# Loading and the first attention layer as one pipeline, with folded weights

### Which function is being tuned?

```python
x = x + _L0_xattn_ref(_layernorm(x), ctx_1024, W_kv, b_kv, W_q, b_q, W1, b1, W2, b2)

def _L0_xattn_ref(_q, _kv, W_kv, b_kv, W_q, b_q, W1, b1, W2, b2):
    kv = _kv @ W_kv + b_kv
    k, v = jnp.split(kv, 2, axis=-1)
    q = _q @ W_q + b_q
    scores = jnp.einsum('bqh,bkh->bqk', q, k)
    attn = jax.nn.softmax(scores, axis=-1)
    out = jnp.einsum('bqk,bkh->bqh', attn, v)
    hidden = jax.nn.gelu(out @ W1 + b1, approximate=False)
    return hidden @ W2 + b2
```

### What does the change do?

The loading stage and the layer become one function, `opening`. Its work is one list of fills of PSUM, written out without a loop, which all engines walk in the same order. In it the keys and values are no longer computed. W_q and the key half of W_kv are multiplied once into `wm`, so that the queries times `wm` meet the turned context itself; the value half and W1 are multiplied once into `wf`, so that the probabilities meet the context itself and their product goes to `wf`. The biases are folded into columns (`small`, `b1f`), with a term for each query (`cs`) that enters the softmax through the bias of the exponential, and GpSimd adds the bias of W2 to x. The scores of the next batch, and the turning of its probabilities, stand between the fills of the wide product and of the last product of this one. x's first batch and the weights are loaded first, then the rest of x, then the context batch by batch, each with a semaphore of its own, and the turning of the context is spread over the batches. The function `head_projections`, which nothing called, is dropped; it is left out here.

```diff
--- before.py
+++ after.py
...
-        load_stage(K)
-        layers = (lambda: single_head_attention(K),
+        if 0 not in stages:
+            load_stage(K)
+        layers = (lambda: opening(K),
...
-def single_head_attention(K):
...
+def opening(K):
     nc, t, sb, sem, PS, X, ctxT = (K[n] for n in ("nc", "t", "sb", "sem", "PS", "X", "ctxT"))
+    ident, identb, ones, eps = K["ident"], K["identb"], K["ones"], K["eps"]
+    def turning(b):
+        return [("c", b, g, f) for g in range(2) for f in range(DT)]
+    def rows_turned(b):
+        return [("t", b, f) for f in range(DT)]
+    def queries(b):
+        return [("q", b, m) for m in range(DT)] + [("cs", b)]
+    def probs(b, q):
+        return [("r", b, q, u) for u in range(2)]
+    def outcome(b):
+        return [("o", b, m) for m in range(DT)]
+    work = [("wt", "q"), ("wt", "k")] + rows_turned(0) + [("m",), ("small",)] + queries(0) + turning(0)
+    work += [("s", 0, 0), ("wt", "v"), ("s", 0, 1), ("wf", 0, 0)] + probs(0, 0)
+    work += [("s", 0, 2), ("wf", 0, 1)] + probs(0, 1) + [("s", 0, 3), ("wf", 1, 0), ("wf", 1, 1)] + probs(0, 2)
+    work += [("b1",)] + turning(1) + rows_turned(1) + probs(0, 3) + queries(1) + outcome(0)
+    for b in range(B):
+        n = b + 1
+        inner = [("h", b, m) for m in range(FT)]
+        if n == B:
+            work += inner + [("y", b, q) for q in range(QT)]
+            continue
+        work += inner[0:2] + [("s", n, 0)] + inner[2:4] + [("s", n, 1)] + inner[4:6] + probs(n, 0) + [("s", n, 2)] + inner[6:8] + probs(n, 1)
+        work += [("s", n, 3), ("y", b, 0)] + probs(n, 2) + [("y", b, 1), ("y", b, 2), ("y", b, 3)]
+        work += (turning(n + 1) + rows_turned(n + 1) if n + 1 < B else []) + probs(n, 3)
+        work += (queries(n + 1) if n + 1 < B else []) + outcome(n)
+    def emptied_by_act(j):
+        return j[0] in ("q", "h") or j[0:2] == ("c", 0)
+    by_act = [j for j in work if emptied_by_act(j)]
+    by_dve = [j for j in work if not emptied_by_act(j) and j[0] != "s"]
+    atA = {j: n for n, j in enumerate(by_act)}
+    atV = {j: n for n, j in enumerate(by_dve)}
     with ExitStack() as c:
+        raw = sb(c, "a0_ctx", [P, B * KT, D])
         wkv = sb(c, "a0_wkv", [P, DT, 2 * D]); wq = sb(c, "a0_wq", [P, DT, D])
         w1 = sb(c, "a0_w1", [P, DT, F]); w2 = sb(c, "a0_w2", [P, FT, D])
...
+        xn = sb(c, "a0_xn", [P, QT, D]); xT = sb(c, "a0_xT", [P, DT, S]); qT = sb(c, "a0_qT", [P, DT, S])
         pr = sb(c, "a0_pr", [P, 2, SK]); pT = sb(c, "a0_pT", [P, KT, S])
...
+        A = Flow([PS[:, 0, :], PS[:, 1, :]], sem("a0_act_full"), sem("a0_act_free"))
+        V = Flow([PS[:, 2, :], PS[:, 3, :]], sem("a0_dve_full"), sem("a0_dve_free"))
         scores = [PS[:, 4:6, :], PS[:, 6:8, :]]
...
         with nc.Block() as block:
             @block.sync
             def _(sp):
+                def context(b):
+                    sp.dma_start(raw[:, KT * b:KT * (b + 1), :], t["ctx_1024"][b].rearrange("(k p) d -> p k d", p=P)).then_inc(ctx_in[b], 16)
+                x = t["x"].rearrange("b (k p) d -> p (b k) d", p=P)
+                sp.dma_start(X[:, 0:QT, :], x[:, 0:QT, :]).then_inc(x0_in, 16)
+                sp.dma_start(wq[:], t["L0_xattn_W_q"].rearrange("(k p) n -> p k n", p=P)).then_inc(wq_in, 16)
+                sp.dma_start(wkv[:], t["L0_xattn_W_kv"].rearrange("(k p) n -> p k n", p=P)).then_inc(wkv_in, 16)
+                for dst, src in ((bk[:], t["L0_xattn_b_kv_cols"][:, 0:DT]), (bv[:], t["L0_xattn_b_kv_cols"][:, DT:2 * DT]),
+                                 (bq[:], t["L0_xattn_b_q_cols"]), (b1[:], t["L0_xattn_b1_cols"]),
+                                 (b2[:], t["L0_xattn_b2"].rearrange("(a n) -> a n", a=1).broadcast_to([P, D]))):
+                    sp.dma_start(dst, src).then_inc(b_in, 16)
+                sp.dma_start(X[:, QT:NT, :], x[:, QT:NT, :]).then_inc(x1_in, 16)
+                context(0)
+                sp.dma_start(w1[:], t["L0_xattn_W1"].rearrange("(k p) n -> p k n", p=P)).then_inc(w1_in, 16)
+                context(1)
+                sp.dma_start(w2[:], t["L0_xattn_W2"].rearrange("(k p) n -> p k n", p=P)).then_inc(w2_in, 16)
+                context(2)
+                context(3)
             @block.gpsimd
             def _(pool):
...
+                pool.wait_ge(b_in, 16 * 5)
+                pool.tensor_copy(bqw[:], bq[:, :, None].broadcast_to([P, DT, P])).then_inc(wide_s, 1)
+                for b in range(B):
+                    if b:
+                        pool.wait_ge(rstd_s, 2)
+                        V.wait_full(pool, 0, atV["t", b - 1, DT - 1])
+                        for k in range(QT):
+                            n = b * QT + k
+                            pool.tensor_scalar(xn[:, k, :], X[:, n, :], mv[:, n, 0:1], rstd[:, n:n + 1], ALU.subtract, ALU.mult).then_inc(xn_s, 1)
+                    x = X[:, b * QT:(b + 1) * QT, :]
+                    pool.wait_ge(*rows_of(b))
+                    pool.tensor_tensor(x, x, b2[:, None, :].broadcast_to([P, QT, D]), ALU.add).then_inc(b2_s, 1)
             @block.tensor
             def _(pe):
+                def turn(o, tiles):
+                    for k, src in enumerate(tiles):
+                        mm = pe.transpose(o[:, k * P:(k + 1) * P], src, ident[:])
+                    return mm
+                def score(b, q):
+                    if q < 2:
+                        if b:
+                            V.wait_done(pe, 0, atV["c", b, 1, DT - 1])
+                        else:
+                            A.wait_done(pe, 0, atA["c", 0, 1, DT - 1])
+                        A.wait_done(pe, 0, atA["q", b, DT - 1])
+                    n = b * QT + q
+                    if n >= 2:
+                        pe.wait_ge(s_exp, n - 1)
+                    for half in range(2):
+                        for k in range(DT):
+                            k0 = b * SK + half * 512
+                            mm = pe.matmul(scores[q % 2][:, half, :], qT[:, k, q * P:(q + 1) * P], ctxT[:, k, k0:k0 + 512],
+                                           start=(k == 0), stop=(k == DT - 1))
+                    mm.then_inc(s_full, 1)
+                def fill(j):
+                    R, n = (A, atA[j]) if emptied_by_act(j) else (V, atV[j])
+                    o = R.bank(n)
+                    R.wait_free(pe, 0, n)
+                    if j[0] == "wt":
+                        pe.wait_ge(idm, 1)
...
+                        mm = turn(o, [src[:, k, c0 + m * P:c0 + (m + 1) * P] for m in range(DT) for k in range(DT)])
+                    elif j[0] == "m":
+                        for a in range(DT):
+                            for m in range(DT):
+                                mm = pe.matmul(o[:, a * D:(a + 1) * D], wT["q"][:, m, a * P:(a + 1) * P], wT["k"][:, m, :],
+                                               start=(m == 0), stop=(m == DT - 1), skip_group_check=True)
+                    elif j[0] == "small":
+                        pe.wait_ge(b_in, 16 * 5)
+                        pe.wait_ge(wide_s, 1)
+                        sides = [(wT["k"][:, :, a * P:(a + 1) * P], bq) for a in range(DT)] + [(wT["q"][:, :, a * P:(a + 1) * P], bk) for a in range(DT)]
+                        for i, (left, right) in enumerate(sides + [(bqw[:], bk)]):
+                            for m in range(DT):
+                                mm = pe.matmul(o[:, i:i + 1], left[:, m, :], right[:, m:m + 1], start=(m == 0), stop=(m == DT - 1), skip_group_check=True)
+                    elif j[0] == "wf":
+                        a, half = j[1:]
+                        pe.wait_ge(w1_in, 16)
+                        V.wait_done(pe, 0, atV["wt", "v"])
+                        for m in range(DT):
+                            mm = pe.matmul(o, wT["v"][:, m, a * P:(a + 1) * P], w1[:, m, half * 512:(half + 1) * 512], start=(m == 0), stop=(m == DT - 1))
+                    elif j[0] == "b1":
+                        for f in range(FT):
+                            for m in range(DT):
+                                mm = pe.matmul(o[:, f:f + 1], w1[:, m, f * P:(f + 1) * P], bv[:, m:m + 1], start=(m == 0), stop=(m == DT - 1),
+                                               skip_group_check=True)
+                    elif j[0] == "c":
+                        b, g, f = j[1:]
+                        pe.wait_ge(ctx_in[b], 16)
+                        mm = turn(o, [raw[:, b * KT + 4 * g + k, f * P:(f + 1) * P] for k in range(4)])
+                    elif j[0] == "t":
+                        b, f = j[1:]
+                        pe.wait_ge(idm, 1)
+                        pe.wait_ge(*rows_of(b))
+                        mm = turn(o, [xn[:, k, f * P:(f + 1) * P] for k in range(QT)])
+                    elif j[0] == "q":
+                        b, m = j[1:]
+                        if b == 0:
+                            V.wait_done(pe, 0, atV["m",])
+                        V.wait_done(pe, 0, atV["t", b, DT - 1])
```

(183 more changed lines are left out.)

322 lines of the change are left out of this document (25 added, 297 removed).

### Where does the old version spend its time?

One profiled execution on the slowest core, in us unless ns is written; L12 is line 12 of the kernel. 1 busy time (PEld: TensorE's weight loads), 2 busy tenths in 40 slices (PEclk: granted clock), 3 DMA queues, 4 the chain that ended last, 5 costly groups with the idle time before them and its releaser, 6 DMA issues. The chain is left out here.

```text
span 3341.4 us, 43557 instructions
## 1 busy us (share of the span) xinstructions
PE 2907.0 (87%) x15172; PEld 1706.8 (51%) x15172; DVE 1531.9 (46%) x3802; ACT 1170.1 (35%) x2231; POOL 837.2 (25%) x723
## 2 busy tenths in 40 slices
PE   5988888799999689986999999729889899978997
PEld 3544443233333479972333333327645555557997
DVE  2122225787787311127777777371255455441111
ACT  2112123155556423321444454422145344332331
POOL 0000000222310223331221200013256455533332
PEclk9999998799999799987999999858899999989998
DMA  3000000533331199964223231061300000018997
GB/s 110 1 0 0 0 7 12 101 66 73 58 58 21 58 313 327 321 192 93 52 52 52 52 49 20 14 244 36 95 7 1 4 1 1 1 54 299 322 321 215
DMA packets 225920, 309.20 MB, mean 93 GB/s; under 512 B 32886, under 2 KB 176144, under 8 KB 225712
## 3 DMA queue, kind: packets, MB, share of 16 engines
q1 hardware_dynamic: 205216, 272.99, 28.8%
q0 software_dynamic: 20496, 33.57, 4.4%
HBM read 258.97 MB, written 46.66 MB: 91 GB/s over the span
## 5 line engine op out<-in xcount | busy, mean ns | idle before, releaser
L1408 DVE CUSTOM_DVE_ANT_0 PS<-PS,L2a_biasq 128x512 f32<-128x512 f32 x512 | 346.3, 711 | 124.0 <-PE PS L1216 123.6
L1337 ACT ACTIVATE L2a_ex<-PS 128x1024 f32<-128x1024 f32 x256 | 261.5, 1025 | 315.0 <-PE PS L1272 314.9
L1411 DVE TENSOR_REDUCE L1a_mx<-PS 128x1 f32<-128x512 f32 x512 | 326.2, 684 | 54.8 <-PE PS L1216 51.7
L1337 ACT ACTIVATE L1a_ex<-PS 128x1024 f32<-128x1024 f32 x256 | 254.5, 1023 | 234.1 <-PE PS L1269 233.2
L3205 POOL TENSOR_SCALAR L3a_sm<-L3a_sm,L3a_rs 128x128 f32<-128x128 f32 (+3 forms) x256 | 273.6, 1092 | 241.5 <-DVE L3a_rs L3416 241.5
L1269 PE MATMUL PS<-L2a_qst,L2a_kst 99*128 99x512 bf16 x512 | 199.6, 390 | 3.7 <-DMA L2a_qst<-L2a_nT 3.7
L1272 PE MATMUL PS<-L2a_biask,identb 128*128 128x512 bf16 x512 | 198.5, 388 | 0.0
L1216 PE MATMUL PS<-L1a_kst,L1a_qst 96*128 96x512 bf16 x512 | 185.5, 399 | 13.5 <-DMA L1a_qst<-L1a_q_parts 12.4
L1216 PE MATMUL PS<-L2a_kst,L2a_qst 96*128 96x512 bf16 x512 | 183.7, 400 | 8.2 <-DVE L2a_mx L1408 6.1
L1943 ACT ACTIVATE L1f_hT<-PS,L1f_b 128x128 f32<-128x128 f32 x312 | 89.3, 368 | 219.6 <-PE PS L1901 219.6
L1269 PE MATMUL PS<-L1a_qst,L1a_kst 99*128 99x512 bf16 x512 | 153.5, 383 | 3.9 <-DMA L1a_qst<-L1a_nT 3.7
(11 more groups left out here) (561 smaller groups left out, 4866.6 us busy)
## 6 DMA issues: line engine op xcount, KB each, us to landing
L1f_w<-in_L_ffn_w_dram SPq DMA_DIRECT2D x78, 1024.0 KB, 7.9
L3f_w<-in_L_ffn_expert_w_dram SPq DMA_DIRECT2D x78, 1024.0 KB, 7.8
L1a_kst<-L1a_k_parts SPq DMA_DIRECT2D x96, 128.0 KB, 4.4
L2a_kst<-L2a_k_parts SPq DMA_DIRECT2D x96, 128.0 KB, 4.2
L2f_w<-in_L_ffn_fc1s_dram SPq DMA_DIRECT2D x8, 1024.0 KB
L2f_w<-in_L_ffn_fc2s_dram SPq DMA_DIRECT2D x8, 1024.0 KB
L1a_k_parts<-L1a_parts SPq DMA_DIRECT2D x8, 768.0 KB, 3.6
L1a_qst<-L1a_q_parts SPq DMA_DIRECT2D x96, 64.0 KB, 5.1
```

Source lines behind the costliest of these rows:

```text
L1337: act.activation(ex[:, n % NE, :], scores[w % 2], ACT.Exp, scale=scale).then_inc(s_exp, 1)
L1408: ins = dve.tensor_tensor_reduce(o, o, biasq[:, q, half * 512:(half + 1) * 512], 1.0, -3e38, ALU.add, ALU.max, mx[:, q, h, half:half + 1])
L1411: ins = dve.reduce_max(mx[:, q, h, half:half + 1], o, AX.X)
```

### How fast was the old version?

| what | value |
| --- | --- |
| time, median of three | 3353.74 us (3350.91 to 3354.24) |
| the profiled execution's own time | 3343.09 us |
| its span in the trace | 3341.4 us |
| TensorE busy with matmuls | 2907.0 us (87%) |
| VectorE busy | 1531.9 us (46%) |
| ScalarE busy | 1170.1 us (35%) |
| GpSimd busy | 837.2 us (25%) |
| TensorE's granted clock, mean of the span | 0.925 |
| last write of x by the first attention layer begins at | 461.0 us |

### What happened to the run time?

Faster: a run takes 4.2% less time than it did.

The changed kernel takes 3211.02 us (median of four, 3204.14 to 3214.62), the kernel before 3352.32 us beside it (3342.93 to 3354.24). The ratio is 0.9581, with a 95% interval of 0.9557 to 0.9606: 141 us faster, where 116 were forecast. 3211 lies in the range from 3208 to 3268, near its lower end.

What follows compares the result with a forecast made beforehand. TensorE was taken to bound the first layer. 98 + 32 + 22 - 9 - 7 - 8 - 12 = 116 us gained put the kernel at 3238 us, between 3208 and 3268, faster with a chance of 0.97.

Steps and rivals of the forecast that it cites:

- TensorE bounds the layer: First layer: TensorE works 97.25 of 110.1 us, so work or waits taken from it move the layer's and kernel's end.
- The work removed: Each batch: keys 7.0, values 9.0, their bias 5.6 and the last product's bias 2.8 us go; 98 us in four.
- The waits: TensorE's idle time, 12.9 us a batch, mostly for scaled probabilities, falls to 5; 32 us go in four batches.
- the wait that stays: Behind the last product's first tile; with copies between dependent products, 5 us a batch were kept for it.
- a way to lose: Denser stretch granted clock 0.72 instead of 0.95: about 110 us more, kernel near 3350; called unlikely, slower given chance 0.015.
- The start: Layer's begin: TensorE starts steady work at about 16 us instead of 38, once the first context batch is in; 22 us.
- The work added: In the layer: context turning 9 us, folded W1 7, its bias with the third turned weight 8, query term 12.
- The 110.1 us: Length taken for one batch of the first layer in the kernel before, with TensorE working 97.25 us of it.

### Why was the forecast right, and what it under-priced?

**The main cause.** The kernel became 141 us faster (ratio 0.9581, interval 0.9557 to 0.9606) because TensorE, which bounds the first layer, has less to do there, is hardly ever idle and keeps its full clock in the steady batches: the layer's last write of x begins at 322.3 us instead of 461.0. The runs divide these 138.7 us step by step:

| step, from the kernel before to the changed one | last write of x begins at | gained |
| --- | --- | --- |
| the kernel before | 461.0 us | |
| loading batch by batch, bias of W2 on GpSimd, no loop | 440.9 us | 20.1 |
| the scores of the next batch between the products of this one, and batch 0's softmax between other products | 383.1 us | 57.8 |
| keys and values folded into the weights | 322.3 us | 60.8 |

Taken away from the changed kernel alone, the folding costs 60.8 us, the order of batches 1 to 3 costs 43.0 and the spread loading 14.0.

**TensorE bounds the layer: right.** The forecast said that what is taken from TensorE, work or waits, moves the end of the layer. With keys and values back in the pipelined kernel a batch took 19.7 us longer, 18.8 of them in TensorE's busy time.

**The work removed, forecast at 98 us: about 94.** In the timeline of the kernel before, keys and values fill 20.35 us of a batch. The last product fills 17.0 with its bias, and 13.9 in the run with the old order of batches 1 to 3, which has no such bias on TensorE. That is 23.45 us in each of four batches. The forecast added the busy times of single instructions, which overlap a little.

**The waits, forecast at 32 us: about 36.** TensorE's idle time from its first steady work on was 423.7 - 371.8 = 51.9 us before and is 304.5 - 288.9 = 15.6 us after. In a batch it fell from 12.85 to 3.15 us, where the forecast left 5. The forecast named the wait that stays, for the probabilities behind the first tile of the last product; it takes 1.5 us.

**The clock, the term that was missing: about 16 us.** The forecast priced every product that stays at its duration before, and spoke of the clock only as a way to lose, if a denser stretch were granted less. It was the other way round, for the reason that it gave itself: low stretches follow idle time. In the kernel before, a low clock behind the softmax cost 2.8 us in the first batch and 4.5 in each of the other three; in the changed kernel the steady batches are at 1.00. With only the old order of batches 1 to 3 put back, the clock fell to 0.96 and 0.92 and the same 241 instructions kept TensorE busy for 71.8 and 75.2 us instead of 68.6. Extra products inside those waits, 16 instructions a batch, brought the clock back to 1.00 and the end of the layer forward by 10.5 us. The Trainium skill describes this for another kernel, in "TensorE: Matmul & The Clock Gate", section "A second HAM failure mode: psum-queue depth-cycling": short and frequent idle times between groups of matmuls make the clock gate swing between its two states. The traces here agree: the kernel before had four waits of 1.9 to 2.3 us in a batch, none longer, and stretches of 6 us at 0.72 and 0.55. Idle time is not the whole account: the changed kernel has one low stretch of its own, in a run of one-column products (last section), whose price is in the work added below.

**The start, forecast 22 us earlier: 19.5.** The first products of the queries begin at 18.2 us, where the first keys began at 37.8; the forecast had 16. TensorE was held by transfers and copies until it turned the first rows at 11.0 us, and then by the folding's own products, not by the context: in the run with keys and values back in the old order TensorE began to turn the context at 16.8 us. The folding's products ran slowly there. The eight instructions that make `wm` took 3.1 us, where eight of the same size take 1.7 in the last product, and eight turned tiles of x took 1.97 us, where eight of the probabilities take 1.04. The trace gives the granted clock as 1.00 until 18.2 us, which these durations don't bear out. Behind that, the first products ran at a low granted clock in both kernels, 0.83 before and 0.67 after, which cost 1.5 and 1.8 us.

**The work added, forecast at 36 us: about 32.** The turning of the context was forecast at 9 and took 3.1 + 3.5 + 2.8 + 2.8 = 12.2; the folded W1 was forecast at 7 and took 6.9; its bias with the third turned weight 8 and took 5.8; the query term 12 and took 4 x 1.7 = 6.8. The last two were priced at 0.2 us for each one-column instruction. One takes 0.11 with its weight load at full clock, and 0.17 in the folded bias, where the granted clock was 0.65.

**The sum.** 94 + 36 + 16 + 19.5 - 32 = 133.5 us, against 138.7 measured; the rest of about 5 us is not attributed to a term. The forecast of 116 had the mechanism of the work and of the waits, and fell short mainly by the clock's 16 us. The other terms were off by 2.5 to 4 us each, two either way, and nearly cancel. The 110.1 us that the forecast called a batch were 105.8; its sum did not use that figure. Two of its sums are off by 1: 64 one-column instructions at 0.2 us are 13 us, where it has 12, and 461 - 116 is 345, where it has 346.

**What did not fit.** The code behind the layer is the same everywhere, but took between 2880.4 and 2897.0 us in the seven traces; why stays open. With both folding and order put back, the layer ended 20.1 us earlier than before and the whole kernel was only as fast as before (ratio 0.9986, interval 0.9968 to 1.0005). A gain of 10 to 20 us in this layer can thus not be read from the total time alone; a change the size of the 138.7 us can.

### What carries over to other kernels?

When TensorE waits again and again for a softmax, the waits are only part of the price: look at the granted clock in the stretches behind them, and compare the same block of matmuls at either level. Here a batch lost 8.6 us in such waits and, in three of four batches, 4.5 more at a lower clock; independent products put between the scores and their probabilities won back all but 1.5 us of the two. The Trainium skill gives the same direction in "Perfetto Trace Analysis", section "Optimization Strategy", which says that interleaving regimes with different limits may help; the old order of batches 1 to 3 cost 43.0 us here. Two projections that use the same input on either side of a product are candidates for folding once the engine that does them is the bound: the folding cost some 20 us once and in query terms, and took 81 us of products away.

### What did the runs show of the hardware?

- An instruction of one column costs less than its row suggests. The 64 instructions of the query term have a mean of 245 ns in the trace, but 16 of them follow each other within 1.70 us, 0.11 us each, while the weight load of such an instruction is shown with 192 ns; the loads overlap, too.
- More work can take less time. With 16 more float32 instructions a batch, placed in waits of 1.9 to 2.5 us, TensorE's batch went from 85.1 and 88.5 us to 82.7 us.
- The clock also fell where TensorE was shown busy throughout. The folded bias of W1 is a run of 32 one-column instructions. In the changed kernel the granted clock fell within it, down to 0.50:

```profile
54.93 5.54 PE L371 MATMUL PS<-a_bv,a_w 128*128 128x1 f32 x32
```

```profile
54.90:60.30 5.40, 5.40 (x33) 5.38 (x33) 0.69 (x1) 0.00 (x0) 0.00 (x0) 0.65 0.00 0
58.00:60.30 2.30, 2.30 (x12) 2.30 (x13) 0.00 (x0) 0.00 (x0) 0.00 (x0) 0.50 0.00 0
60.30:64.00 3.70, 3.55 (x17) 2.84 (x17) 2.19 (x5) 0.00 (x0) 0.00 (x0) 0.58 0.00 0
```

With the loading as a stage of its own the same 32 instructions ran at 1.00 and took 3.6 us, and the clock was 0.52 in the 3.5 us behind them:

```profile
79.21 3.73 PE L361 MATMUL PS<-a_bv,a_w 128*128 128x1 f32 x32
```

```profile
79.20:82.80 3.60, 3.60 (x33) 3.59 (x33) 0.69 (x1) 0.00 (x0) 0.00 (x0) 1.00 0.00 0
82.80:86.30 3.50, 3.50 (x18) 3.04 (x18) 2.15 (x4) 0.00 (x0) 1.51 (x2) 0.52 0.00 0
```

It fell at this place in both runs with batches 1 to 3 in the old order, too. With keys and values back and the order kept, a kernel without such instructions, it was 1.00 in every stretch from 16 to 127 us. No run takes these instructions out alone, and waits of 1.3 us and less stand ahead of them, so they are a likely cause of this low stretch and not a shown one.
